# A vision tower kernel: the maxima of seven heads sent by ACT's own queue, sums normalised a head earlier, no padding columns

## The chip, the cores and the metric

One Trainium2 chip, one core. The metric is the device time of one execution in microseconds, the median of three runs. Five engines work side by side, each with its own instruction queue, and meet at semaphores: TensorE (PE; its weight loads are listed as PEld), VectorE (DVE), ScalarE (ACT), GpSimd (POOL) and SyncE (SP), which in this kernel only issues DMA transfers.

## The reference

Sixteen images of 5 x 49 = 245 tokens with 192 features go through two transformer layers with a local mask, one causal attention layer with low-rank corrections of its weights, and an 8-bit feed-forward layer. Attention is what matters here (12 heads of 16 features):

```python
for l in range(2):
    xn = _ln(h, ln1_w[l], ln1_b[l])
    qkv = (xn @ qkv_w[l].T).reshape(B, N, 3, H, hd)
    attn = jnp.einsum('bhnd,bhmd->bhnm', q, k) * (scale * temp[l])
    attn = jnp.where(mask[None, None], attn, -1000000000.0)
    attn = jax.nn.softmax(attn, axis=-1)
    o = jnp.einsum('bhnm,bhmd->bhnd', attn, v)          # heads put side by side again
    h = h + o @ proj_w[l].T + proj_b[l]
    xm = _ln(h, ln2_w[l], ln2_b[l])
    h = h + gelu(xm @ fc1_w[l].T + fc1_b[l]) @ fc2_w[l].T + fc2_b[l]
h = h + causal_attention_lora(_layernorm(h))             # the third attention layer
h = h + quantised_feed_forward(_layernorm(h))
```

The softmax subtracts the maximum of each row of scores before the exponential.

## The kernel before

The stages follow each other: patch embedding; attention and MLP of layer 0; attention and MLP of layer 1; the causal attention (called layer 2 here); the feed-forward. The token count 245 is padded to `NP` = 256, in two tiles of 128.

Attention runs as a pipeline of steps. Step n works on five images at once: the scores, exponentials and sums of image n; the maxima of image n+1; queries, keys and values of image n+2 and n+1; the normalised input of image n+3; the projection of image n-1. Steps -1 and 0 and the last four are written out, steps 1 to 12 are a loop. Each engine runs the same step from its own list, in an order written out by hand: `slot(hd)` on TensorE and `slots(...)` on ACT and DVE are one head, 0 to 11, with other work between them.

What one head does: TensorE multiplies keys and queries once for the maxima (`max_product`, L1151, tile `max_scores`), DVE reduces them to one maximum for each row (`maxima`, L839; L842 and L843 in the causal layer). One image later TensorE multiplies them again the other way round (`prob_product`, L1181, tile `prob_scores`), ACT takes the exponential twice (L613 in 32 bits, L616 or L619 in 16 bits), GpSimd forms the low half (L488, L491), and TensorE multiplies with the values three heads later (`attend`, L1202, into `attended` or `turn`).

The maximum is subtracted by the second product itself: one partition of the query tile, `qT[MAXROW]`, holds the negative maxima. They get there by this path, for a first group of heads (g = 0: `FIRST` = 8 heads) and a second one (g = 1: the other four):

- `set_max` (DVE, L849) writes the scaled maxima of the group into `offset`, when the last head of the group is reduced;
- `max_turn` (TensorE, L1165) transposes them into a bank, for g = 1 the one that holds the sums of the image before, so that it waits until `normalise` (DVE, L862 and L864) has read these;
- `max_row` (DVE, L857) copies the result into `offset_row`;
- `row_of_maxima` (SP, L424) issues the DMA that writes it into `qT`. The first product of the group, `prob_product` of head 0 or of head `FIRST`, waits for its landing (`max_in`).

SP issues all transfers of the pipeline from one queue, in this order in step n: `spread` of image n+1 for g = 1, the row of maxima of image n for g = 1, `save` of image n+2 (L406, L407), `spread` of image n+2 for g = 0 (L417), the row of maxima of image n+1 for g = 0. `save` writes queries and keys of the image (high and low halves, `stage_hi`, `stage_lo`) to memory, when ACT (`qk_high`, L597 and L599) and DVE (`qk_low`, L822 and L825) have split them. `spread` waits for the save to land and reads it back in six transfers, three into `qT` and three into `kT`; `max_product` of head 0 or of head `FIRST` waits for all six (`qk_in`). DVE's `max_row` for g = 0 comes behind head 9, that for g = 1 behind head 4.

ACT's list in the second half of a step is: heads 4 and 5, `o_high`, `values`, heads 6 and 7, half of `norm_apply`, head 8, its other half, head 9, `x_high`, heads 10 and 11. ACT issues no DMA.

Before the first product of image 0 in each layer TensorE runs 24 products of constants (`warm`, L1056); they too stand behind the wait for the row.

`turn_x` (L1061) transposes activations with four products over 128 rows. `x_high`, `o_high`, `qk_high` (ACT), `x_out`, `o_out`, `qk_low` (DVE) and `turned_product` (TensorE, L1104) work on 256 columns for each half, padding included; `xT`, `oT`, `stage_hi` and `stage_lo` are the tiles.

## Time and profile before

| | |
|---|---|
| median of 3 runs | 1467.48 us (1461.39 to 1468.34) |
| the profiled execution: its own time | 1470.12 us |
| the profiled execution: its span, first to last instruction | 1468.3 us |
| mean granted TensorE clock over the span | 0.893 of full speed |
| TensorE products busy | 1143.9 us (78%) |
| DVE busy | 897.1 us (61%) |
| ACT busy | 843.8 us (57%) |
| GpSimd busy | 757.3 us (52%) |
| moved by DMA | 74.35 MB, mean 51 GB/s |

The attention of layer 0 runs from about 140 to 410 us, that of layer 1 from 560 to 820, that of layer 2 from 990 to 1275. Instructions that issue a DMA are not counted as busy. In rows in order of time the columns are start (us), duration (us; of merged instructions from the first start to the last end), engine, line, operation, output <- input, shape, count, and in brackets the idle time of the engine before it and what ended it.

### The profile page before, as it was taken

How to read it: one execution, taken by the hardware profiler on the slowest of the kernel's cores; microseconds unless marked ns; L12 is line 12 of the kernel's file. 1: busy time of each engine (PE TensorE's matmuls, PEld its weight loads, DVE VectorE, ACT ScalarE, POOL GpSimd, SP SyncE). 2: the span in 40 equal slices, each digit the busy share in tenths (PEclk: the TensorE clock that was granted, in tenths of full speed). 3: DMA queues.
4: the chain of work that ended last, by engine and by line, in shares of the span. 5: the costliest groups of instructions: out<-in, count | busy, mean ns of one | idle time of the engine just before them, and what ended most of it. 6: DMA issues, size and time to landing. Idle time of an engine off the chain costs nothing. (4 is left out here: it accounts for less than half of the span.)

```text
span 1468.3 us, 42772 instructions
## 1 busy us (share of the span) xinstructions
PE 1143.9 (78%) x15133; PEld 977.4 (67%) x15133; DVE 897.1 (61%) x2279; ACT 843.8 (57%) x1867; POOL 757.3 (52%) x932
## 2 busy tenths in 40 slices
PE   3776788888879996888888879987899998633660
PEld 2655677777768885677777768876788887512250
DVE  3542567777734444677777344435677777467986
ACT  2432467877744343677777533434677787542862
POOL 3332356767656551666766545533667676721030
PEclk9887789999989998999999779998999999855875
DMA  7442111221100001122122000001121222100002
GB/s 230 158 139 70 55 56 54 72 63 54 56 2 0 0 0 55 57 64 67 58 65 68 6 1 0 0 27 53 54 59 54 63 64 61 32 27 1 0 1 82
DMA packets 121009, 74.35 MB, mean 51 GB/s; under 512 B 14523, under 2 KB 117693, under 8 KB 120932
## 3 DMA queue, kind: packets, MB, share of 16 engines
q1 hardware_dynamic: 120932, 73.33, 16.8%
q8 instruction: 48, 0.79, 0.2%
q14 instruction: 29, 0.24, 0.1%
HBM read 51.09 MB, written 21.88 MB: 50 GB/s over the span
## 5 line engine op out<-in xcount | busy, mean ns | idle before, releaser
L488 POOL TENSOR_TENSOR prob_parts<-probs,prob_parts 128x352 f16<-128x352 f32 x384 | 324.1, 851 | 190.9 <-ACT prob_parts L616 190.4
L613 ACT ACTIVATE probs<-prob_scores 128x352 f32<-128x352 f32 (+1 forms) x576 | 277.1, 481 | 212.9 <-PE prob_scores L1181 208.7
L839 DVE TENSOR_REDUCE row_max<-max_scores 128x2 f32<-128x352 f32 x384 | 199.7, 521 | 157.2 <-PE max_scores L1151 156.0
L1181 PE MATMUL prob_scores<-qT,kT 128*128 128x176 f16 (+2 forms) x1152 | 187.4, 245 | 44.3 <-DMA qT<-offset_row 39.1
L491 POOL TENSOR_TENSOR prob_parts<-probs,prob_parts 128x384 f16<-128x384 f32 x192 | 173.9, 913 | 91.5 <-ACT prob_parts L619 88.9
L1151 PE MATMUL max_scores<-kT,qT 128*128 128x176 f16 (+2 forms) x1152 | 190.1, 248 | 16.2 <-DMA kT<-qk_saved 14.3
L616 ACT ACTIVATE prob_parts<-prob_scores 128x352 f16<-128x352 f32 x384 | 181.8, 473 | 0.0
L1104 PE MATMUL work<-xT,qkv_w 96*128 96x256 f16 (+1 forms) x864 | 135.3, 300 | 4.4 <-DVE xT L803 4.4
L514 POOL TENSOR_TENSOR pixel_parts<-hid,pixel_parts 128x490 f16<-128x490 f32 x96 | 113.9, 1214 | 45.9 <-DVE pixel_parts L936 45.9
L1202 PE MATMUL turn<-v,prob_parts 128*128 128x17 f16 x3168 | 123.3, 171 | 6.0 <-POOL prob_parts L488 3.0
L1202 PEld LDWEIGHTS turn<-v,prob_parts 128*128 128x128 f16 x3168 | 118.1, 96 | 14.7 <-POOL prob_parts L488 7.3
L1202 PEld LDWEIGHTS attended<-v,prob_parts 128*128 128x128 f16 x3168 | 120.1, 97 | 11.6 <-POOL prob_parts L488 6.9
L1202 PE MATMUL attended<-v,prob_parts 128*128 128x17 f16 x3168 | 124.1, 171 | 3.5 <-POOL prob_parts L488 2.4
L1151 PEld LDWEIGHTS max_scores<-kT,qT 128*128 128x128 f16 x1152 | 105.7, 100 | 24.3 <-DMA kT<-qk_saved 14.9
L1181 PEld LDWEIGHTS prob_scores<-qT,kT 128*128 128x128 f16 x1152 | 83.8, 96 | 52.5 <-ACT prob_parts L616 29.5
L1329 PE MATMUL work<-fc_w,pixel_parts 128*128 128x192 f16 x1080 | 103.2, 252 | 1.3 <-DVE h L816 1.3
L1104 PEld LDWEIGHTS work<-xT,qkv_w 96*128 96x128 f16 (+1 forms) x864 | 90.4, 107 | 19.4 <-DVE xT L803 4.9
L842 DVE TENSOR_REDUCE row_max<-max_scores 128x1 f32<-128x128 f32 x192 | 55.0, 286 | 78.2 <-PE max_scores L1151 77.1
L579 ACT ACTIVATE xn<-h,shift,rstd 128x192 f32 (+1 forms) x160 | 86.2, 562 | 27.2 <-DVE shift L795 27.2
L1031 PE MATMUL work<-patch_w,pixel_parts 128*128 128x192 f16 x576 | 63.3, 274 | 45.3 <-DVE row_bias L709 25.3
L1329 PEld LDWEIGHTS work<-fc_w,pixel_parts 128*128 128x128 f16 x1080 | 94.2, 100 | 3.4 <-DVE h L816 2.0
L619 ACT ACTIVATE prob_parts<-prob_scores 128x384 f16<-128x384 f32 x192 | 95.6, 498 | 0.0
(227 smaller groups left out, 2292.2 us busy)
## 6 DMA issues: line engine op xcount, KB each, us to landing
qk_saved<-stage_hi SPq DMA_DIRECT2D x48, 192.0 KB, 2.1
qk_saved<-stage_lo SPq DMA_DIRECT2D x48, 192.0 KB, 2.3
qT<-qk_saved SPq DMA_DIRECT2D x144, 64.0 KB, 2.4
kT<-qk_saved SPq DMA_DIRECT2D x144, 64.0 KB, 2.6
pixels<-in_pixels SPq DMA_DIRECT2D x8, 768.0 KB, 5.0
hid<-in_pixels SPq DMA_DIRECT2D x8, 768.0 KB, 6.1
qT<-qk_saved SPq DMA_DIRECT2D x144, 32.0 KB, 1.8
kT<-qk_saved SPq DMA_DIRECT2D x144, 32.0 KB, 1.8
```

What stands on the lines that cost most here:

```text
L488: pool.tensor_tensor(local_view(lo), probs[hd % PB][:, 0:2 * WIDE].rearrange("p (a c) -> p a c", a=2), local_view(hi), ALU.subtract).then_ ...
L491: pool.tensor_tensor(lo[:, 0:3 * P], probs[hd % PB][:, :], hi[:, 0:3 * P], ALU.subtract).then_inc(probs_lo, 1)
L514: pool.tensor_tensor(hid_parts[b][:, 1, 2 * g:2 * g + 2, 0:N], hid[b][:, 2 * g:2 * g + 2, 0:N], hid_parts[b][:, 0, 2 * g:2 * g + 2, 0:N], ...
L613: act.activation(probs[hd % PB][:, 0:width], scores[:, 0:width], ACT.Exp, scale=1 / SS).then_inc(exp_done, 1)
L616: act.activation(local_view(hi), scores[:, 0:2 * WIDE].rearrange("p (a c) -> p a c", a=2), ACT.Exp, scale=1 / SS).then_inc(exp_done, 1)
L619: act.activation(hi[:, 0:3 * P], scores[:, 0:3 * P], ACT.Exp, scale=1 / SS).then_inc(exp_done, 1)
L839: dve.tensor_reduce(row_max[b][:, :, hd], scores[:, 0:2 * WIDE].rearrange("p (t k) -> p t k", t=2), AX.X, ALU.max).then_inc(max_done, 1)
L1104: last = pe.matmul(dst, lhsT=qkv_w[l][0:rows, c, w, tile * P:(tile + 1) * P], rhs=xT[b][0:rows, c, x, :], start=(c == 0 and x == 0 and w = ...
L1151: last = pe.matmul(dst[:, at:at + n], lhsT=qT[b][:, hd, t * P:(t + 1) * P], rhs=kT[b][:, hd, k:k + n], start=(l < DEPTH), stop=True, skip_ ...
L1181: last = pe.matmul(dst[:, at:at + w], lhsT=kT[b][:, hd, t * P:(t + 1) * P], rhs=qT[b][:, hd, q:q + w], start=(l < DEPTH), stop=True, skip_ ...
L1202: last = pe.matmul(out[:, t, hd, :], lhsT=pr[:, x, col:col + P], rhs=v[b][:, w, kt, hd, :], start=first_part, stop=True, skip_group_check= ...
L1329: pe.matmul(dst, lhsT=hid_parts[b][:, x, c, t * P:(t + 1) * P], rhs=fc2_w[l][:, c, w, :], start=(c == 0 and x == 0 and w == 0), stop=False)
```

## The change

- `FIRST` is 7: the first group has seven heads, the second five. DVE's `set_max` for g = 0 comes behind head 6 and not 7, TensorE's `max_turn` for g = 0 ahead of slot 8 and not behind it, DVE's `max_row` for g = 0 behind head 8 and not 9.
- The row of maxima for g = 0 is issued by ACT, on ACT's own DMA queue, behind its head 9 (`early_maxima`). SP keeps the row for g = 1, at its old place (`late_maxima`).
- `normalise` comes behind DVE's head 2 and not 3, ahead of both `qk_low`; `max_turn` for g = 1 comes behind slot 3, ahead of the first half of `values`, and not behind slot 4. DVE's `max_row` for g = 1 stays behind head 4. `norm_shift` comes ahead of head 5, `o_out` ahead of head 7 behind `set_max`.
- The transposes, copies, subtractions and products named above work on 245 columns of 256. The padding of `xT`, `oT`, `stage_hi` and `stage_lo` is set to zero once, by seven more memsets on DVE at the start.

```diff
--- before.py
+++ after.py
@@ -48,7 +48,7 @@
 STACK = 3 * HD
 MAXROW = STACK
 MASK0 = 64
-FIRST = 8
+FIRST = 7
 BAR = 2.0 ** 15
 SIDE = 15
 REACH = 3
@@ -417,24 +417,21 @@
                     sp.dma_start(t[b][at * HD:(at + 1) * HD, heads, :],
                                  rows.rearrange("(h d) n -> d h n", d=HD)).then_inc(qk_in[g], 16)
 
-        def row_of_maxima(l, m, b, g):
-
-            sp.wait_ge(max_out, count(l, 2, m, g + 1))
-            heads = (slice(0, FIRST), slice(FIRST, HEADS))[g]
-            sp.dma_start(qT[b][MAXROW:MAXROW + 1, heads, :].rearrange("a h (t q) -> a (h t) q", q=P),
-                         offset_row[g][:, :]).then_inc(max_in[g], 16)
+        def late_maxima(l, m, b):
+
+            sp.wait_ge(max_out, count(l, 2, m, 2))
+            sp.dma_start(qT[b][MAXROW:MAXROW + 1, FIRST:HEADS, :].rearrange("a h (t q) -> a (h t) q", q=P),
+                         offset_row[1][:, :]).then_inc(max_in[1], 16)
 
         for l in range(DEPTH + 1):
             def step(n, b):
                 if within(n + 1):
                     spread(l, n + 1, 1 - b, 1)
                 if within(n):
-                    row_of_maxima(l, n, b, 1)
+                    late_maxima(l, n, b)
                 if within(n + 2):
                     save(l, n + 2, b)
                     spread(l, n + 2, b, 0)
-                if within(n + 1):
-                    row_of_maxima(l, n + 1, 1 - b, 0)
 
             save(l, 0, 0)
             spread(l, 0, 0, 0)
@@ -570,7 +567,7 @@
 
         def turned_halves(place, t):
 
-            return (place[0:C, :].rearrange("p (c n) -> p c n", c=2), t[0:C, :, 0, :])
+            return (place[0:C, :].rearrange("p (c n) -> p c n", c=2)[:, :, 0:N], t[0:C, :, 0, 0:N])
 
         def norm_apply(stage, n, b, t):
             s = norms[stage]
@@ -594,10 +591,16 @@
                 act.wait_ge(qk_mm, count(l, 2, m, i + 1))
                 need(act, qk_saved, count(l, 2 * 16, m, -2 * 16))
                 if i == 0:
-                    act.activation(stage_hi[b][:, 2, :], work[1][:, 0:NP], ACT.Copy).then_inc(qk_hi, 1)
+                    act.activation(stage_hi[b][:, 2, 0:N], work[1][:, 0:N], ACT.Copy).then_inc(qk_hi, 1)
                 else:
-                    act.activation(stage_hi[b][:, 0:2, :], work[0][:, :].rearrange("p (c n) -> p c n", c=2),
+                    act.activation(stage_hi[b][:, 0:2, 0:N], work[0][:, :].rearrange("p (c n) -> p c n", c=2)[:, :, 0:N],
                                    ACT.Copy).then_inc(qk_hi, 1)
+
+            def early_maxima(m, b):
+
+                act.wait_ge(max_out, count(l, 2, m, 1))
+                act.dma_start(qT[b][MAXROW:MAXROW + 1, 0:FIRST, :].rearrange("a h (t q) -> a (h t) q", q=P),
+                              offset_row[0][:, :]).then_inc(max_in[0], 16)
 
             def values(m, b):
                 act.wait_ge(v_mm, count(l, 1, m, 1))
@@ -647,6 +650,8 @@
                 if has_x:
                     norm_apply(x_stage, x_image, 1 - b, 1)
                 slots(9)
+                if has_next:
+                    early_maxima(next_one, 1 - b)
                 if has_x:
                     x_high(x_stage, x_image, 1 - b)
                 slots(10, 11)
@@ -760,8 +765,12 @@
                                      ALU.subtract).then_inc(w_lo, 1)
             return steps
 
-        for ones_row in (xT[0], xT[1], oT):
-            dve.memset(ones_row[C:C + 1, :, :, :], 1.0)
+        for turned in (xT[0], xT[1], oT):
+            dve.memset(turned[0:C, :, :, N:NP], 0.0)
+            dve.memset(turned[C:C + 1, :, :, :], 1.0)
+        for b in (0, 1):
+            dve.memset(stage_hi[b][:, :, N:NP], 0.0)
+            dve.memset(stage_lo[b][:, :, N:NP], 0.0)
         patch_low(0, 0)
         steps = prepare(0, 1)
         constants()
@@ -800,15 +809,14 @@
             s = norms[stage]
             dve.wait_ge(xT_hi, count(s, 1, n, 1))
             place = x_place(stage, n)
-            dve.tensor_tensor(xT[b][0:C, :, 1, :], place[0:C, :].rearrange("p (c n) -> p c n", c=2),
-                              xT[b][0:C, :, 0, :], ALU.subtract).then_inc(xT_ready, 1)
+            dve.tensor_tensor(xT[b][0:C, :, 1, 0:N], place[0:C, :].rearrange("p (c n) -> p c n", c=2)[:, :, 0:N], xT[b][0:C, :, 0, 0:N], ALU.subtract).then_inc(xT_ready, 1)
 
         def attention(l, following):
             stage = att_stage[l]
 
             def o_out(n):
                 dve.wait_ge(oT_hi, count(l, 1, n, 1))
-                dve.tensor_tensor(oT[0:C, :, 1, :], work[0][0:C, :].rearrange("p (c n) -> p c n", c=2), oT[0:C, :, 0, :],
+                dve.tensor_tensor(oT[0:C, :, 1, 0:N], work[0][0:C, :].rearrange("p (c n) -> p c n", c=2)[:, :, 0:N], oT[0:C, :, 0, 0:N],
                                   ALU.subtract).then_inc(oT_ready, 1)
 
             def residual(n):
@@ -819,11 +827,11 @@
             def qk_low(m, b, i):
                 dve.wait_ge(qk_hi, count(l, 2, m, i + 1))
                 if i == 0:
-                    dve.tensor_tensor(stage_lo[b][:, 2, :], work[1][:, 0:NP], stage_hi[b][:, 2, :],
+                    dve.tensor_tensor(stage_lo[b][:, 2, 0:N], work[1][:, 0:N], stage_hi[b][:, 2, 0:N],
                                       ALU.subtract).then_inc(qk_lo, 1)
                 else:
-                    dve.tensor_tensor(stage_lo[b][:, 0:2, :], work[0][:, :].rearrange("p (c n) -> p c n", c=2),
-                                      stage_hi[b][:, 0:2, :], ALU.subtract).then_inc(qk_lo, 1)
+                    dve.tensor_tensor(stage_lo[b][:, 0:2, 0:N], work[0][:, :].rearrange("p (c n) -> p c n", c=2)[:, :, 0:N],
+                                      stage_hi[b][:, 0:2, 0:N], ALU.subtract).then_inc(qk_lo, 1)
 
             def v_low(m, b):
                 dve.wait_ge(v_ready, count(l, 1, m, 1))
@@ -883,32 +891,32 @@
                 if has_norm:
                     norm_stats(*image_of(far), 1 - b)
                 slots(2)
-                if has_ahead:
-                    qk_low(ahead, b, 0)
-                slots(3)
                 if has_done:
                     normalise(done, 1 - b)
                 if isinstance(n, int) and n == IMAGES and following:
                     following["high"]()
-                slots(4)
+                if has_ahead:
+                    qk_low(ahead, b, 0)
+                slots(3)
                 if has_ahead:
                     qk_low(ahead, b, 1)
+                slots(4)
                 if has_current:
                     max_row(n, b, 1)
-                slots(5)
                 if has_norm:
                     norm_shift(*image_of(far), 1 - b)
-                slots(6)
+                slots(5, 6)
+                if has_next:
+                    set_max(next_one, 1 - b, 0)
                 if has_done:
                     o_out(done)
                 slots(7)
                 if has_next:
-                    set_max(next_one, 1 - b, 0)
                     v_low(next_one, 1 - b)
-                slots(8, 9)
+                slots(8)
                 if has_next:
                     max_row(next_one, 1 - b, 0)
-                slots(10)
+                slots(9, 10)
                 if has_norm:
                     x_out(*image_of(far), 1 - b)
                 slots(11)
@@ -1057,9 +1065,10 @@
 
         def turn_x(place, src, done):
             for c in range(2):
-                for t in range(2):
-                    last = pe.transpose(place[0:C, c * NP + t * P:c * NP + (t + 1) * P],
-                                        src[:, t * D + c * C:t * D + (c + 1) * C], ident32[:, :])
+                for t, n in enumerate((P, N1)):
+                    at = c * NP + t * P
+                    last = pe.transpose(place[0:C, at:at + n], src[0:n, t * D + c * C:t * D + (c + 1) * C],
+                                        ident32[0:n, 0:n])
             last.then_inc(done, 1)
 
         def affine(dst, left, t, weights, lo, hi):
@@ -1101,7 +1110,7 @@
 
                 for c in range(2):
                     for x, w, rows in parts(C + c):
-                        last = pe.matmul(dst, lhsT=qkv_w[l][0:rows, c, w, tile * P:(tile + 1) * P], rhs=xT[b][0:rows, c, x, :],
+                        last = pe.matmul(dst, lhsT=qkv_w[l][0:rows, c, w, tile * P:(tile + 1) * P], rhs=xT[b][0:rows, c, x, 0:N],
                                          start=(c == 0 and x == 0 and w == 0), stop=(c == 1 and x == 1))
                 return last
 
@@ -1115,15 +1124,15 @@
                             pe.wait_ge(h_ready, IMAGES)
                     elif isinstance(m, int) and m == 1:
                         pe.wait_ge(qk_lo, count(l, 2, 0, 1))
-                    turned_product(work[1][:, 0:NP], b, 2).then_inc(qk_mm, 1)
+                    turned_product(work[1][:, 0:N], b, 2).then_inc(qk_mm, 1)
                     return
                 if i == 1:
                     need(pe, h_ready, count(stage, 1, m, -3) if not isinstance(m, int) or m >= 4 else
                          count(stage, 1, 0, -1))
                     need(pe, qk_lo, count(l, 2, m, 0))
-                    turned_product(work[0][:, 0:NP], b, 0)
+                    turned_product(work[0][:, 0:N], b, 0)
                 else:
-                    turned_product(work[0][:, NP:2 * NP], b, 1).then_inc(qk_mm, 1)
+                    turned_product(work[0][:, NP:NP + N], b, 1).then_inc(qk_mm, 1)
 
             def values(m, b, t):
                 if t == 0:
@@ -1251,11 +1260,11 @@
                 if last:
                     pe.wait_ge(max_done, count(l, HEADS, n, HEADS))
                     following["ahead"](3)
+                if has_current:
+                    max_turn(n, b, 1)
                 if has_next:
                     values(next_one, 1 - b, 0)
                 slot(4)
-                if has_current:
-                    max_turn(n, b, 1)
                 if has_next:
                     values(next_one, 1 - b, 1)
                 slot(5)
@@ -1265,9 +1274,9 @@
                 if last:
                     following["ahead"](6)
                 slot(7)
-                slot(8)
                 if has_next:
                     max_turn(next_one, 1 - b, 0)
+                slot(8)
                 if has_done:
                     project(done, 0)
                 slot(9)
```

## Rows read from the trace of the kernel before

**Rows 1.** Busy time by stretch of the span: steady steps of layers 0 and 2.

```profile
core 0: us, PE busy (x) PEld busy (x) DVE busy (x) ACT busy (x) POOL busy (x), PEclk, DMA share, GB/s
...
213.00:388.00 175.00, 150.00 (x2686) 133.79 (x2683) 131.75 (x320) 134.20 (x342) 120.63 (x155) 0.98 0.21 63
...
1060.00:1255.00 195.00, 177.55 (x2745) 159.74 (x2746) 146.63 (x475) 150.56 (x364) 138.34 (x163) 1.00 0.20 59
```

**Rows 2.** Who waited for whom: us in total, times, longest us.

```profile
PE prob_scores L1181 <- DMA qT<-offset_row: 39.1, 30, 2.7
...
PE prob_scores L1085 <- DMA qT<-offset_row: 13.8, 14, 2.8
...
PE prob_scores L1056 <- DMA qT<-offset_row: 13.0, 3, 4.5
```

**Rows 3.** TensorE in order of time, one steady step of layer 0.

```profile
233.39 0.32 PE L1181 MATMUL prob_scores<-qT,kT 128*128 128x176 f16 x2 [1.16 <-DMA qT<-offset_row]
233.60 0.32 PE L1151 MATMUL max_scores<-kT,qT 128*128 128x176 f16 x2
233.76 0.82 PE L1104 MATMUL work<-xT,qkv_w 96*128 96x256 f16 x6
...
239.25 0.22 PE L1165 MATMUL turn<-ident,offset 128*8 128x128 f16 x1 [0.41 <-DVE o L864]
...
241.87 0.31 PE L1181 MATMUL prob_scores<-qT,kT 128*128 128x176 f16 x2
...
243.00 0.33 PE L1181 MATMUL prob_scores<-qT,kT 128*128 128x176 f16 x2 [0.17 <-ACT prob_parts L616]
...
249.05 0.32 PE L1181 MATMUL prob_scores<-qT,kT 128*128 128x176 f16 x2 [1.15 <-DMA qT<-offset_row]
249.28 0.32 PE L1151 MATMUL max_scores<-kT,qT 128*128 128x176 f16 x2
```

**Rows 4.** SP's DMA issues in order of time, the same step.

```profile
240.28 0.67 SPq L424 DMA_DIRECT2D qT<-offset_row  x1
...
245.37 1.38 SPq L417 DMA_DIRECT2D kT<-qk_saved  x3
246.86 0.53 SPq L424 DMA_DIRECT2D qT<-offset_row  x1
```

**Rows 5.** The last of the step's six spread transfers, alone.

```profile
DMA to landing us min/median/max: 2.4/2.4/2.4
```

**Rows 6.** DVE in order of time, the same step.

```profile
245.88 0.20 DVE L857 COPY offset_row<-turn 16x128 f16<-16x128 f16 x1
```

**Rows 7.** ACT in order of time, the same step.

```profile
240.56 0.46 ACT L613 ACTIVATE probs<-prob_scores 128x352 f32<-128x352 f32 x1 [0.84 <-PE prob_scores L1181]
...
245.64 0.46 ACT L616 ACTIVATE prob_parts<-prob_scores 128x352 f16<-128x352 f32 x1
```

**Rows 8.** SP's issues for g = 0: images 0, 1, 4, 14 of layer 0.

```profile
156.72 0.63 SPq L424 DMA_DIRECT2D qT<-offset_row  x1
...
176.59 0.55 SPq L424 DMA_DIRECT2D qT<-offset_row  x1
...
231.22 0.54 SPq L424 DMA_DIRECT2D qT<-offset_row  x1
...
387.61 0.54 SPq L424 DMA_DIRECT2D qT<-offset_row  x1
```

**Rows 9.** Busy time, an early step of layer 0; columns as in rows 1.

```profile
196.00:200.00 4.00, 2.90 (x28) 2.37 (x29) 0.78 (x2) 1.02 (x3) 1.08 (x2) 0.66 0.20 55
```

**Rows 10.** DVE in order of time, ahead of the first step of layer 0.

```profile
153.41 0.20 DVE L857 COPY offset_row<-attended 16x128 f16<-16x128 f16 x1
```

**Rows 11.** DVE in order of time, ahead of the first step of layer 2.

```profile
1001.36 0.20 DVE L857 COPY offset_row<-attended 16x128 f16<-16x128 f16 x1
```

**Rows 12.** SP in order of time, at the same place.

```profile
1003.68 0.53 SPq L424 DMA_DIRECT2D qT<-offset_row  x1
```

**Rows 13.** DVE in order of time, at the start of the kernel.

```profile
7.99 1.22 DVE L703 TENSOR_TENSOR pixel_parts<-pixels,pixel_parts 128x1024 f16<-128x1024 f32 x1 [3.91 <-ACT pixel_parts L544]
```

## The prediction

> **What bounds the kernel now.** I read the busy time by stretch first [rows 1]. In the steady attention steps TensorE is busy 150 of 175 us, ACT 134, DVE 132, at a granted clock of 0.98 or more: no engine is full, TensorE is nearest, so its idle time is the question. The list of waits [rows 2] gives the largest single answer: its score products wait for the row of maxima, 39.1 + 13.8 + 13.0 = 65.9 us of 1470.
>
> Then one step in order of time [rows 3]. The first product of an image starts at 233.39, that of the next at 249.05: 15.66 us, with 1.15 idle at its end. The reader is to see who is late. DVE has copied the row at 245.88 + 0.20 = 246.08 [rows 6], but SP issues it only at 246.86, behind its six `spread` transfers [rows 4]; TensorE starts 2.19 us after the issue. So 0.78 of the 1.15 is SP's queue.
>
> What decides the size is one line lower. `max_scores` of the next image follows at 249.28 [rows 3], and it waits for those six transfers. The last of them is issued two thirds into its group of three, 245.37 + 0.92 = 246.29 [rows 4], and lands 2.4 us later [rows 5], at 248.69. The two transfers land nearly together; with the row gone from SP, the other is still there.
>
> **The change part by part.** (a) *The row from ACT, steady steps.* DVE copies one head earlier; ACT reaches the issue behind head 9, at the latest when it has ended, 245.64 + 0.46 = 246.10 [rows 7], against 246.86. The copy is done before that, so ACT does not wait for it. Then the first product starts by 248.3. The maxima product cannot start before about 248.8 (248.69 and 0.1 for the start) where it now starts at 249.28: 0.48 us sooner. Its own chain (queries and keys, split, save, spread) gets shorter by the padding: eighteen products that take 3 x 0.82 us now [rows 3], of which 11/256 is 0.1. DVE's copy for g = 1, which SP's save stands behind, keeps the same work ahead of it and moves by nothing. Upper end 0.58 us a step.
>
> Lower end: ACT's issue falls between SP's spreads (now until 246.75 [rows 4]), and no row shows two queues issuing at once. If they take turns, each spread behind it is late by one issue, 0.53 to 0.67 [rows 4], and the gain is nothing. SP takes 1.38/3 = 0.46 us for 64 KB and 0.53 for the 4 KB of the row [rows 4], so an issue is mostly handling in the queue, not bytes, and two queues should do that side by side: I take 0.45. The Trainium skill says otherwise (Perfetto Trace Analysis, "DMA Instruction — HWDGE (DVE, Sync)"): the descriptor generator is shared by two sequencers and locked for exclusive use; by that this term falls away and the sum below ends 15 us higher. No run yet shows which holds.
>
> The loop has ten steps from 231.22 to 387.61 in layer 0 [rows 8], 15.64 each; with the next one, 11 in each local layer, and 12 in layer 2, which waits at the same place [rows 2]. 34 x 0.45 = 15.3 us (0 to 20).
>
> (b) *The early steps.* The first three intervals of layer 0 take (231.22 - 176.59)/3 = 18.21 us [rows 8], 2.57 more than the steady ones, because the clock falls behind the longer wait there: 0.66 granted over 196 to 200 us [rows 9], a mix of the 1.2 and 2.4 GHz levels; it did not fall behind waits of 1.15. The pattern stands in layer 1 with three and in layer 2 with two steps: eight, some 21 us. A slow step makes the save late, so the spread and the row, so the next wait is long again. The change shortens that wait but does not remove it, since the spread stays. I take one slow step less in each layer, 3 x 2.57 = 7.7, and 0.45 for the other five, 2.3: 10.0 (0 to 25).
>
> (c) *The first step of each layer.* Before image 0, SP is inside the spread of image 1: the copy ends at 153.61 [rows 10], the issue is at 156.72 [rows 8]; in layer 2, 1001.56 [rows 11] and 1003.68 [rows 12]. 3.11 and 2.12 sooner, layer 1 between them: 7.8. ACT has no exponentials there. The copy itself comes a head earlier; against that, the row now lands beside six spreads in flight, and if it shares its way with two of them that is 2 x 0.46 later [rows 4], 2.8 in three layers. I let the two cancel and take 7.8 (5 to 10), inside the 13.0 us of waiting [rows 2].
>
> (d) *Seven heads.* The row for g = 1 is needed one head sooner, at the product of 241.87 instead of 243.00 [rows 3], but SP issues it no sooner than 240.28 [rows 4]. With the 2.19 of the other row it lands at 242.47: a new wait of 0.6 us. It had landed by 243.00, so at most 1.13. Costed at nothing, because ACT is busy without a gap from 240.56 on [rows 7] and reaches head 7 late anyway; without that cover it costs 0.6 a step, and SP's spread, not this, still sets the step's end.
>
> (e) *`normalise` a head sooner, `max_turn` of g = 1 before slot 4.* TensorE's 0.41 us there [rows 3] stays: both ends move by about a head. Nothing, 0.1 either way. Behind the waiting transpose are `values` and slot 4, whose maxima DVE needs for its copy; DVE is still splitting keys then.
>
> (f) *ACT's queue.* One issue a step, 0.53 to 0.67 if it costs ACT what it costs SP [rows 4]. Behind it stand `x_high` and heads 10 and 11; the product of the next head 0 needs head 10. ACT has (175 - 134)/11.2 = 3.6 us idle a step [rows 1], at the step's start, so the delay ends there. Nothing; 0.1 to 0.2 if not.
>
> (g) *Padding elsewhere and seven memsets.* Shorter copies and transposes off the chain: nothing. The memsets, some 40 columns each, fall into DVE's 3.91 us of waiting for the first pixels [rows 13]; without that cover, at the 0.20 us of a 128-column copy [rows 6], 1.4 us once.
>
> Sum: 15.3 + 10.0 + 7.8 = 33.1 off the profiled execution's 1470.1, 1437.0. That execution lies 2.6 above the median of the runs, so 1434.
>
> **The rivals.** *The queues take turns*: SP's spreads behind ACT's issue are late by it and lose what the row gained. Term a goes, b is halved, c stays: 1467.5 - 5 - 7.8 = 1455. For it: the issue falls right among the spreads. Against: issue time does not follow bytes. 0.17. The Trainium skill's rule of the locked generator is this rival.
>
> *The spread is not what comes next.* If it lands earlier, as the first steps shift everything, the whole 1.15 goes: 34 x 1.15 = 39, all slow steps recover, 21, and 8: 1399. Against: the 248.69 above. 0.09.
>
> *Slower: the new wait at head 7 drops the clock.* At 0.6 us it is harmless; if the row for g = 1 takes the 1.13 it may, TensorE idles there as long as at the step's end before, and is idle again at `max_turn` and at the step's end. Deciding point: idle stretches above the 1.15 that the clock has stood. Each step that loses the clock costs 2.57; in half of the 34, 44, less the 8 of term c: 1503. For it: the margin is thin. Against: 0.6 is likelier, and the old, longer wait is gone. 0.11.
>
> *Nothing to measure*: some turns, some clock loss, 1460 to 1475. 0.09.
>
> **How the numbers follow.** My forecast, 1434 with its own range 1418 to 1450, gets 0.54. A measurement of this kernel tells about 0.5% from no change, 7 us. Faster by more: 0.54 + 0.17 + 0.09 = 0.80; within it 0.09; slower 0.11. The range that leaves out no more than two in ten goes from 1403 (a part of the second rival) to 1464 (the turns, and a part of the last).
>
> **What would show it.** Right: the waits on the row almost vanish, and `max_scores` waits for `kT<-qk_saved` instead, once a step; steps of 15.1 to 15.3 us; the clock at full after one or two early steps; the first constant products 2 to 3 us sooner. SP's spread cadence of 0.46 us unbroken where ACT issues: the first rival falls; one interval of 1 us: it stands. Wrong would be: steps of 15.6 with the wait only renamed; no wait left at all; or a granted clock under 0.9 in the steady stretch.

## The result and the profile after

The changed kernel takes 1431.58 us (median of 4 runs, 1428.89 to 1433.14) against 1467.91 for the kernel before on the same chip (4 runs, 1461.39 to 1468.63): a ratio of 0.9756, 95% interval 0.973 to 0.9782. The forecast was 1434.

The waits, as in [rows 2] (us in total, times, longest us). The row's 65.9 us have become 9.5 + 7.1 and some 4, and a new name is on top. Of its 40.2, 13.5 are waits at the starts of layers 0 and 1, where the kernel before waited 14.3 too.

```profile
PE max_scores L1160 <- DMA kT<-qk_saved: 40.2, 29, 8.8
...
PE work L1070 <- ACT xn L576: 17.9, 39, 0.9
...
PE prob_scores L1190 <- DMA qT<-offset_row: 9.5, 28, 2.1
...
PE prob_scores L1064 <- DMA qT<-offset_row: 7.1, 3, 3.1
```

The steady stretches of layers 0 and 2, columns as in [rows 1]: the granted clock stays at full.

```profile
205.00:365.00 160.00, 139.84 (x2577) 126.00 (x2576) 121.07 (x307) 126.95 (x324) 114.22 (x148) 1.00 0.22 63
1025.00:1195.00 170.00, 162.39 (x2478) 143.51 (x2475) 132.24 (x433) 137.25 (x331) 124.74 (x149) 1.00 0.21 63
```

TensorE in order of time, one steady step of layer 0, to be read against [rows 3]:

```profile
250.07 0.33 PE L1160 MATMUL max_scores<-kT,qT 128*128 128x176 f16 x2 [0.50 <-DMA kT<-qk_saved]
...
254.50 0.22 PE L1174 MATMUL turn<-ident,offset 128*10 128x128 f16 x1 [0.37 <-DVE o L872]
...
258.68 0.32 PE L1190 MATMUL prob_scores<-qT,kT 128*128 128x176 f16 x2 [0.24 <-DMA qT<-offset_row]
...
261.68 0.63 PE L1070 MATMUL work<-ident,xn 128*96 128x128 f32 x4 [0.55 <-ACT xn L576]
...
265.41 0.32 PE L1160 MATMUL max_scores<-kT,qT 128*128 128x176 f16 x2 [0.93 <-DMA kT<-qk_saved]
```

The first product of the next image no longer waits; `max_scores` behind it does, for the spread. The other engines in the same step, first SP's issues, then ACT, then DVE:

```profile
256.72 0.75 SPq L423 DMA_DIRECT2D qT<-offset_row  x1
257.80 0.39 SPq L406 DMA_DIRECT2D qk_saved<-stage_hi  x1
258.25 0.47 SPq L407 DMA_DIRECT2D qk_saved<-stage_lo  x1
260.57 1.27 SPq L417 DMA_DIRECT2D qT<-qk_saved  x3
261.88 1.66 SPq L417 DMA_DIRECT2D kT<-qk_saved  x3
```

```profile
261.03 0.76 ACTq L602 DMA_DIRECT2D qT<-offset_row  x1
261.04 0.59 ACT L576 ACTIVATE xn<-h,shift,rstd 128x192 f32 x1
261.48 0.50 ACT L616 ACTIVATE probs<-prob_scores 128x352 f32<-128x352 f32 x1
```

```profile
255.42 0.67 DVE L833 TENSOR_TENSOR stage_lo<-work,stage_hi 128x490 f16<-128x490 f32 x1 [0.31 <-ACT stage_hi L596]
256.49 0.20 DVE L865 COPY offset_row<-turn 10x128 f16<-10x128 f16 x1
...
260.75 0.20 DVE L865 COPY offset_row<-turn 14x128 f16<-14x128 f16 x1
```

Of the 1.66 us of SP's last group the first issue takes 0.72 and each of the others 0.43, so the last spread is issued at 263.12. It lands 2.17 us later, at 265.29, and `max_scores` starts at 265.41, 0.12 behind the landing, as it does in every steady step of layer 0. ACT's issue at 261.03 follows the copy's end, 260.95, at once. SP's second group of three, 1.38 us in [rows 4], now takes 1.45 to 1.67 in the ten steady steps of layer 0, 1.61 in the mean.

DVE's copies of the row mark each step, so they cut the time into phases. Layer 0 after the change:

```profile
145.84 0.20 DVE L865 COPY offset_row<-attended 14x128 f16<-14x128 f16 x1
160.83 0.20 DVE L865 COPY offset_row<-turn 10x128 f16<-10x128 f16 x1
226.07 0.20 DVE L865 COPY offset_row<-turn 10x128 f16<-10x128 f16 x1
363.29 0.20 DVE L865 COPY offset_row<-attended 10x128 f16<-10x128 f16 x1
391.86 0.21 DVE L865 COPY offset_row<-attended 10x128 f16<-10x128 f16 x1 [2.04 <-PE attended L1174]
```

From the first copy for g = 0 to the first for g = 1 is the first step, 15.0 us; then four early intervals, 65.2; nine steady ones, 137.2; the last two, 28.6. Layer 1 is cut alike; layer 2 has three early and ten steady intervals. Summed over the three layers, from one profiled execution each, with some of the experiments told below:

| us | first steps | early, 11 | steady, 28 | last, 6 | sum |
|---|---|---|---|---|---|
| before | 47.4 | 195.7 | 445.5 | 87.9 | 776.5 |
| after | 40.8 | 185.1 | 434.1 | 83.5 | 743.4 |
| ACT's issue alone | 41.6 | 190.9 | 442.8 | 86.6 | 761.9 |
| order alone | 46.6 | 186.3 | 443.6 | 86.5 | 763.0 |
| save ahead of the late row | 38.0 | 174.1 | 422.7 | 79.6 | 714.4 |
| both rows by ACT | 40.4 | 173.7 | 421.8 | 81.1 | 717.0 |
| the same, old middle | 42.5 | 177.7 | 445.5 | 83.3 | 748.9 |

The change takes 33.1 us out of attention: 6.6 + 10.6 + 11.4 + 4.4, rounded. The other 4.3 of the two profiled spans' 37.4 lie outside. The profiled execution of before reached its first copy at 153.41 [rows 10], that of every kernel built since between 144.8 and 148.1, the one with nothing but `FIRST` changed among them (146.92); so some 6 us there are not the change, and the stages behind it gave some 3 of that back.

### The profile page after: what moved, and what is told of

It is laid out like the page before. It is cut to its first block and busy times, and to the rows that moved or that the text cites. A ratio compares the mean times of both kernels' runs of the same rounds, so it can differ in the third digit from the quotient of the medians.

```text
span 1430.9 us, 42761 instructions
## 1 busy us (share of the span) xinstructions
PE 1127.1 (79%) x15133; PEld 964.6 (67%) x15133; DVE 885.6 (62%) x2286; ACT 843.3 (59%) x1867; POOL 757.4 (53%) x932
## 5 line engine op out<-in xcount | busy, mean ns | idle before, releaser
L1160 PE MATMUL max_scores<-kT,qT 128*128 128x176 f16 (+2 forms) x1152 | 188.0, 246 | 41.6 <-DMA kT<-qk_saved 40.2
L1190 PE MATMUL prob_scores<-qT,kT 128*128 128x176 f16 (+2 forms) x1152 | 186.6, 244 | 10.6 <-DMA qT<-offset_row 9.5
L1113 PE MATMUL work<-xT,qkv_w 96*128 96x245 f16 (+1 forms) x864 | 124.3, 284 | 4.3 <-DVE xT L812 4.3
L1113 PEld LDWEIGHTS work<-xT,qkv_w 96*128 96x128 f16 (+1 forms) x864 | 86.2, 103 | 13.7 <-DVE xT L812 4.9
```

The source lines that it names most:

```text
L1113: last = pe.matmul(dst, lhsT=qkv_w[l][0:rows, c, w, tile * P:(tile + 1) * P], rhs=xT[b][0:rows, c, x, 0:N], start=(c == 0 and x == 0 and w ...
L1160: last = pe.matmul(dst[:, at:at + n], lhsT=qT[b][:, hd, t * P:(t + 1) * P], rhs=kT[b][:, hd, k:k + n], start=(l < DEPTH), stop=True, skip_ ...
L1190: last = pe.matmul(dst[:, at:at + w], lhsT=kT[b][:, hd, t * P:(t + 1) * P], rhs=qT[b][:, hd, q:q + w], start=(l < DEPTH), stop=True, skip_ ...
```

## The experiments

**Which chain sets the step's end.** My theory: the spread, and ahead of it in SP's queue the late row that waits for DVE's copy for g = 1. Two kernels move that row out of the save's way. (before on this chip, for the first four kernels: 1465.26)

```diff
-                if within(n):
-                    late_maxima(l, n, b)
                 if within(n + 2):
                     save(l, n + 2, b)
+                if within(n):
+                    late_maxima(l, n, b)
+                if within(n + 2):
                     spread(l, n + 2, b, 0)
```

> The changed kernel with SP's save of image n+2 issued ahead of the row for the last five heads of image n. If SP's spread sets the end of the steady step, as the trace of after says (max_scores waits 0.93 us for it), the save starts about 1.4 us sooner and the step loses 0.5 to 1 us, though the row for the last heads is 0.6 later: 1398 to 1416 us. If the step is bound by ACT or TensorE and the wait only stands where there was time anyway: 1428 to 1435 us. If the later row costs more than the earlier save gives: above 1435 us.

1404.55 us (ratio 0.961, 0.9562 to 0.9658). The steady step of layer 0 falls from 15.25 to 14.68. Its waits and steady stretch: the spread is gone from the steady steps (two waits are left, at the starts of layers 0 and 1), and the late row is next, with 0.75 to 0.80 us in each steady step of layer 0.

```profile
PE prob_scores L1191 <- DMA qT<-offset_row: 26.1, 30, 3.3
...
PE max_scores L1161 <- DMA kT<-qk_saved: 14.2, 2, 8.7
```

```profile
215.00:345.00 130.00, 115.77 (x2172) 106.61 (x2170) 103.21 (x260) 108.47 (x275) 97.40 (x125) 1.00 0.23 67
```

The second kernel gives the late row to ACT too, behind head 5 of the current image:

```diff
+            def late_maxima(m, b):
+                act.wait_ge(max_out, count(l, 2, m, 2))
+                act.dma_start(qT[b][MAXROW:MAXROW + 1, FIRST:HEADS, :]...,
+                              offset_row[1][:, :]).then_inc(max_in[1], 16)
...
                 slots(4, 5)
+                if has_current:
+                    late_maxima(n, b)
```

> The changed kernel with the row for the last five heads issued by ACT too, behind its head 5, so that SP issues save and spread alone. If the spread sets the step's end: the save 1.4 us sooner, the row for the last heads 0.3 later: 1396 to 1412 us. If issuing on ACT has a price of its own (0.75 us of ACT for each issue, in its busy stretch): 1415 to 1430 us. If the step is bound elsewhere: 1428 to 1435 us.

1400.77 us (0.9588, 0.9533 to 0.9643), the lowest of all, though its interval overlaps that of the kernel above. SP's save, in order of time, against DVE's split that it needs:

```profile
251.56 0.38 SPq L406 DMA_DIRECT2D qk_saved<-stage_hi  x1
```

```profile
250.68 0.67 DVE L833 TENSOR_TENSOR stage_lo<-work,stage_hi 128x490 f16<-128x490 f32 x1 [0.20 <-ACT stage_hi L588]
251.86 0.20 DVE L865 COPY offset_row<-turn 10x128 f16<-10x128 f16 x1
```

The save follows the split by 251.56 - 251.35 = 0.21 us and no longer asks for the copy; in the changed kernel it came 257.80 - 256.09 = 1.71 behind it, after the copy and the row's issue. Both kernels show that in the changed one SP's queue order sets the step.

**The parts.** The row for g = 0 put back on SP behind the spread, all else as changed:

```diff
                     spread(l, n + 2, b, 0)
+                if within(n + 1):
+                    sp.wait_ge(max_out, count(l, 2, n + 1, 1))
+                    sp.dma_start(qT[1 - b][MAXROW:MAXROW + 1, 0:FIRST, :]...,
+                                 offset_row[0][:, :]).then_inc(max_in[0], 16)
...
-                if has_next:
-                    early_maxima(next_one, 1 - b)
```

> The changed kernel with one part undone: the row of maxima for the first seven heads is issued by SP again, behind the spread; the earlier copies, normalise and the 245 columns stay. If the gain comes from the row leaving SP's queue: 1456 to 1466 us, the first product of each image waits for the row again, about 1 us a step. If it comes from the earlier copies and normalise or from the padding: 1431 to 1440 us.

1449.21 us (0.9891, 0.9831 to 0.9952), between the two: somewhat under half of the gain stays. The other way round, the kernel before with only the issue moved:

```diff
-                if within(n + 1):
-                    row_of_maxima(l, n + 1, 1 - b, 0)
...
                 slots(9)
+                if has_next:
+                    early_maxima(next_one, 1 - b)
```

> The kernel before with one part done alone: the row for its first eight heads is issued by ACT behind head 9. If the row leaving SP's queue is the gain: 1433 to 1441 us, the steady steps of layer 0 near 15.3 us, with max_scores waiting for the spread. If the order and the padding are the gain: 1462 to 1468 us.

1449.42 us (0.9901, 0.9873 to 0.993): again between the two. Its trace shows what it lacks. A steady step, DVE, ACT, then TensorE:

```profile
298.69 0.20 DVE L863 COPY offset_row<-turn 16x128 f16<-16x128 f16 x1
```

```profile
298.92 0.53 ACTq L603 DMA_DIRECT2D qT<-offset_row  x1
299.51 0.59 ACT L583 ACTIVATE xT<-work 96x512 f16<-96x512 f32 x1 [0.60 <-DVE offset_row L863]
```

```profile
301.64 0.32 PE L1187 MATMUL prob_scores<-qT,kT 128*128 128x176 f16 x2 [0.93 <-ACT prob_parts L620]
```

ACT issues 0.03 us behind the copy's end, 298.89, where SP was 0.78 late. But the issue now falls among SP's spreads, and the row takes 2.60 us from issue to landing; in the kernel before, issued behind them, it took 2.07. So it lands at 301.52, and TensorE starts 0.12 behind it, at 301.64. The profile names ACT's `prob_parts` for this wait, but the product needs ACT's exponentials only up to head 10, which are done at 300.81; in all the steady steps of layer 0 it starts 0.12 us behind the row's landing. From the copy's end to the landing pass 2.60 us in the mean of the steady steps of layer 0, 2.79 before; in layer 2 it is 2.49 against 2.45. The steady steps follow: 15.41 us against 15.59, and 16.55 against 16.46. Without the earlier copy the row still ends the step.

Five kernels, in three sets of runs on three chips, each set with the kernel before beside it, take the rest apart. For the padding, all the edits of this kind and the memsets, alone and taken out:

```diff
-                              xT[b][0:C, :, 0, :], ALU.subtract).then_inc(xT_ready, 1)
+            ..., xT[b][0:C, :, 0, 0:N], ALU.subtract).then_inc(xT_ready, 1)
```

> The kernel before with the padding columns left out and the memsets added, nothing else. Theory (as predicted, padding shortens the chain by about 0.1 us a step): 3 us and a little from early steps, 1459 to 1465. Rival (the 16 us that the change kept with the row back on SP are mostly padding): 1449 to 1455.

> The changed kernel with all 256 columns as before and without the seven memsets; row from ACT, seven heads and the new order kept. Theory (padding is worth 0.1 us a step): 1433 to 1438. Rival (padding is most of what the change is worth without ACT's issue): 1442 to 1449.

1461.9 (0.9961, 0.9941 to 0.998) and 1436.98 (0.9785, 0.9755 to 0.9816; the change 0.9756): about 4 to 6 us, as the theory of both had it, though the intervals are nearly as wide. For the order, with both rows on SP and 256 columns, first the whole of it, then two pieces: `FIRST` alone, and `FIRST` with the copy for the next image a head earlier on DVE and TensorE.

```diff
-FIRST = 8
+FIRST = 7
...
-                slots(8, 9)
+                slots(8)
                 if has_next:
                     max_row(next_one, 1 - b, 0)
-                slots(10)
+                slots(9, 10)
...
-                slot(8)
                 if has_next:
                     max_turn(next_one, 1 - b, 0)
+                slot(8)
```

> The changed kernel without ACT's issue and without the padding part: seven heads and the new order alone, the row for g = 0 behind SP's spread as before. Theory (nothing in the order reaches the step's end while SP's queue holds the row; its worth shows only in a few early steps): 1455 to 1466, steady steps 15.5 to 15.6 us in the local layers. Rival (the order by itself is most of the 16 us that the change kept with the row back on SP): 1448 to 1454.

> The kernel before with seven heads for the first row and nothing else: SP issues both rows where it did. Theory (the worth of the order without ACT's issue, 17 us, needs the earlier copy; the number of heads alone moves only which heads wait for which row): 1460 to 1469. Rival (it is the smaller first group that helps): 1448 to 1456.

> The kernel before with seven heads and the copy of g = 0 a head earlier (set_max, max_row and max_turn for the next image), the middle of the step in the old order, all 256 columns, both rows by SP. Theory (the earlier copy of g = 0 is what the order is worth without ACT): 1446 to 1454. Rival (the new middle, with normalise and the second split a head earlier, is what it is worth): 1457 to 1467.

1449.03 (0.9887, 0.986 to 0.9914): the theory fell, the order alone is worth some 17 us. Seven heads alone 0.9984 (0.9962 to 1.0005, 1458.98 us), nothing; with the earlier copy 0.9945 (0.9919 to 0.9972, 1453.04 us), 8 us. The 1453.04 lies in the theory's range, but the kernel before took only 1461.65 on that chip, so the size is midway between theory and rival; by difference, across two chips, the middle adds the other half. By the table, 9.4 of order alone's 13.5 us in attention are in the early steps, only 1.9 in the 28 steady ones.

**The middle of the step.** `normalise`, the second split of the keys, `norm_shift` and `max_turn` for g = 1 in the old order, first in the changed kernel, then with both rows on ACT:

```diff
-                if has_done:
-                    normalise(done, 1 - b)
                 if has_ahead:
                     qk_low(ahead, b, 0)
                 slots(3)
+                if has_done:
+                    normalise(done, 1 - b)
+                slots(4)
                 if has_ahead:
                     qk_low(ahead, b, 1)
-                slots(4)
...
-                if has_current:
-                    max_turn(n, b, 1)
                 if has_next:
                     values(next_one, 1 - b, 0)
                 slot(4)
+                if has_current:
+                    max_turn(n, b, 1)
```

> The changed kernel with the middle of the step in the old order: normalise behind head 3, the second split of the keys and norm_shift a head later, the transpose for g = 1 behind slot 4's values; row from ACT, seven heads, earlier copy of g = 0 and the padding as changed. Theory (as predicted, this part is worth nothing): 1429 to 1436. Rival (an earlier split and transpose bring the save and so the spread forward): 1438 to 1448, steps 0.3 to 0.5 us longer.

> The changed kernel with both rows issued by ACT and the middle of the step in the old order. Theory (with no row ahead of SP's save the second split of the keys, a head later in the old order, is what starts the save, and the new order begins to pay): 1402 to 1412, against 1401 with the new order. Rival (the order of the middle is worth nothing here either): 1395 to 1403.

1428.07 us (0.9719, 0.9686 to 0.9752) beside the change's 0.9756: worth nothing there, within the noise. But 1430.33 (0.9772, 0.974 to 0.9804) with both rows on ACT, against 0.9588: worth some 27 us, more than either side expected. TensorE, DVE and ACT in one of its steps, then busy times, columns as in [rows 1], of a stretch behind the wait of 226.88 and of about one step each:

```profile
258.18 0.32 PE L1191 MATMUL prob_scores<-qT,kT 128*128 128x176 f16 x2 [1.31 <-DMA qT<-offset_row]
```

```profile
254.89 0.20 DVE L865 COPY offset_row<-turn 10x128 f16<-10x128 f16 x1
```

```profile
255.51 0.72 ACTq L600 DMA_DIRECT2D qT<-offset_row  x1
```

```profile
229.00:232.00 3.00, 2.85 (x29) 2.42 (x27) 0.85 (x2) 2.53 (x7) 1.70 (x2) 0.50 0.21 59
240.00:255.00 15.00, 12.99 (x247) 11.91 (x244) 11.35 (x29) 12.30 (x31) 10.91 (x15) 1.00 0.23 66
255.00:271.00 16.00, 14.35 (x253) 13.16 (x250) 11.50 (x30) 12.45 (x31) 11.05 (x15) 0.89 0.21 62
```

The late row is issued 0.42 us behind its copy, and TensorE starts 2.67 behind the issue; with `max_turn` after slot 4 that is too late for head 7. It is not the save that binds, as my theory had it, but the row. And the clock has a part in it. TensorE waits 1.31 to 1.33 us at head 7 in every steady step of layer 0, and behind five of the nine the granted clock falls to half (1.2 GHz) for about 3 us. Of the 18 steady steps of layers 0 and 1, eight take 15.1 us and ten 15.9 to 16.2. Of the 23.7 us that the steady steps lose by the table against both rows by ACT, some 9 are this difference; the rest came at full clock.

The changed kernel with the old middle shows one thing more. The body of the loop holds two steps, and in every second one ACT's issue falls here a little later into SP's first group. SP, then ACT, in two steps that follow each other:

```profile
248.59 1.37 SPq L417 DMA_DIRECT2D kT<-qk_saved  x3
...
263.57 1.69 SPq L417 DMA_DIRECT2D kT<-qk_saved  x3
```

```profile
247.83 0.76 ACTq L602 DMA_DIRECT2D qT<-offset_row  x1
...
262.74 0.76 ACTq L602 DMA_DIRECT2D qT<-offset_row  x1
```

SP's first groups begin at 247.28 and 262.26. An issue 0.55 us behind the beginning leaves the second group at 1.37, one 0.48 behind lengthens it to 1.69, and over the nine steady steps of layer 0 those of the first kind take 14.97 us, those of the second 15.24. In the changed kernel the two steps whose group took only 1.45 and 1.46 are the shortest of the nine too, 15.11 and 15.07.

**Do the queues take turns?** ACT's row in two issues instead of one:

```diff
-                act.dma_start(qT[b][MAXROW:MAXROW + 1, 0:FIRST, :]...,
-                              offset_row[0][:, :]).then_inc(max_in[0], 16)
+                for lo, hi in ((0, 4), (4, FIRST)):
+                    act.dma_start(qT[b][MAXROW:MAXROW + 1, lo:hi, :]...,
+                                  offset_row[0][2 * lo:2 * hi, :]).then_inc(max_in[0], 16)
```

> The changed kernel, with ACT's row of seven heads issued as two DMAs (four and three heads) instead of one. Theory (queues partly take turns: beside ACT's one issue SP's following group of three took 1.66 us instead of 1.38): a second issue delays the keys' spread by about 0.28 us more, in some 34 steps 9 us: 1438 to 1443. Rival (the 1.66 is not ACT's doing, issue time is each queue's own): no change, 1428 to 1435, and the group behind it stays at 1.66 or less.

1442.87 us (0.9828, 0.9797 to 0.9858). SP's issues and ACT's in one steady step:

```profile
264.21 1.27 SPq L417 DMA_DIRECT2D qT<-qk_saved  x3
265.52 1.86 SPq L417 DMA_DIRECT2D kT<-qk_saved  x3
```

```profile
264.68 0.68 ACTq L603 DMA_DIRECT2D qT<-offset_row  x1
265.39 0.70 ACTq L603 DMA_DIRECT2D qT<-offset_row  x1
```

The second group goes from 1.61 to 1.89 in the mean of the steady steps of layer 0 (1.86 to 1.92), and the step from 15.25 to 15.52, still ended by the spread: `max_scores` starts 0.12 behind its landing. As the theory had it: an issue of ACT costs SP's spread some 0.25 us.

## Why the prediction was right, point by point

- **What bounds it.** Right: the spread is next, and `max_scores` starts 0.12 us behind its landing. A shorter way to it through SP's queue is worth another 21 to 25 us, by the ratios.
- **(a) The row from ACT, steady steps.** 15.3 said; 11.4 + 4.4 = 15.8 measured, 0.34 a step in layer 0, 0.49 in layer 2. In layer 0 it came about differently from the 0.45 that I took: the 0.58 of the upper end less about 0.25 for the queues gives 0.33. By the trace the room was a little smaller: the last spread of before landed at 248.76 and not 248.69, and the start takes 0.12, so 0.40 to gain, 0.50 with the padding, and less the queues 0.25 to 0.27. Why layer 2 gains more, though one of SP's issues there is lengthened alike (0.68 to 0.76 instead of 0.43), is not shown. Both ends hold a part of the truth; I had the two queues work side by side. And the issue alone brings only 2.7 in the 28 steady steps: without the earlier copy the row, slowed among the spreads, still lands last. I took that copy as given and didn't price it.
- **(b) The early steps.** 10.0 said, 10.6 measured. The size was right, the cause not shown: I put it down to the shorter wait that ACT's issue leaves, but the order alone, with the row on SP, takes 9.4 and the issue alone 4.8. These steps hang on the clock and on one execution each: seven heads alone, no faster than before, takes 191.7 in them, 4.0 less. How each part shortens them stays open.
- **(c) The first steps.** 7.8 said, 6.6 measured; ACT's issue alone gives 5.9, the order alone 0.8. So it is the issue; all kernels with this row on SP take 46.6 to 51.3 here, all with it on ACT 38.0 to 43.1. The row does land later beside six spreads, as I allowed for: in layer 0 the copy begins at 145.84, ACT issues at 146.08 and TensorE starts at 149.94, 3.86 behind the issue instead of 2.19; in layers 1 and 2 it is 3.29 and 2.54. Against the 2.11, 2.15 and 2.21 of the kernel before that is 3.2 us in three layers, where I allowed for 2.8; so the constant products start 1.3 to 1.8 us sooner behind the copy, not 2 to 3.

```profile
146.08 1.40 ACTq L602 DMA_DIRECT2D qT<-offset_row  x1
```

```profile
149.94 1.46 PE L1064 MATMUL prob_scores<-causal_prob,identb 128*128 128x256 bf16 x6 [3.08 <-DMA qT<-offset_row]
```

- **(d) Seven heads.** A new wait of 0.6 forecast, 0.24 seen at 258.68, and the spread's wait behind it takes it up. Right.
- **(e) The middle.** Nothing, as said, and TensorE's 0.41 is still 0.37. That holds for this change only: some 8 us without ACT's issue, by difference, and some 27 with both rows on ACT. A wait that I did not name came: the transposes of `xn` wait 0.55 for ACT; the spread's wait behind them, 0.93, is longer.
- **(f) ACT's queue.** Nothing, as said, but for another reason than the idle time at the step's start. ACT's issue at 261.03 runs while three activations that stand ahead of it in ACT's list, from 261.04 on, are still to come, and is over before `x_high`, the next behind it, could start.
- **(g) Padding and memsets.** Nothing forecast beyond the 0.1 a step that stands in the upper end of (a), 3.4 us in 34 steps; 4 to 6 us measured, with 3 us to either side. The memsets are done at 4.96 and DVE still waits 3.03 us for the first pixels:

```profile
4.87 0.09 DVE L773 MEMSET stage_lo<- 128x33 f16 x1
7.99 1.23 DVE L708 TENSOR_TENSOR pixel_parts<-pixels,pixel_parts 128x1024 f16<-128x1024 f32 x1 [3.03 <-ACT pixel_parts L541]
```

- **The rivals.** *The queues take turns* is true by about 0.25 of the 0.53 to 0.67 us, and so did not decide. The sign that I named for it came out between the two: in SP's cadence of 0.46 one interval, from 261.88 to 262.65, is 0.77 and not 1. By the Trainium skill (Perfetto Trace Analysis, "DMA Instruction — HWDGE (DVE, Sync)"), the descriptor generator is locked for exclusive use by an issue until all its descriptors are made, and the time that the profiler shows for an issue holds the wait for that lock. The trace agrees in so far as SP's next issue takes 0.72 us instead of 0.43; it does not show which part of that is such a wait. *Spread not next* fell with the 40.2 us of waiting for it. *The clock drops at head 7* fell for this change, whose wait there is 0.24; with the save ahead of the late row it is 0.75 to 0.80 in the steady steps of layer 0, and the clock stays at 1.00. But the mechanism is real: with both rows on ACT and the old middle the wait is 1.31 to 1.33, and the clock falls in ten of 18 steps, at 0.8 to 1.1 us each and not the 2.57 that I took.

The terms were off by +0.5, +0.6 and -1.2 us, and the last two intervals of each layer, counted among the steady ones in (a), gave 0.73 each. That the sum of attention meets 33.1 is in part luck: the intervals behind the slow clock alone differ by 2 us from step to step.

## What to carry to other kernels

Look one line below the largest wait: what the next instruction waits for bounds what the removal can bring, and here it gave the size of a steady step's gain to some 0.1 us. Then follow that second wait up its queue: the row that waits for DVE ahead of SP's save was worth two thirds as much as the whole change. A part that is worth nothing in one kernel (the middle of the step) can be what another part needs, so parts are tried together as well as alone. And where the profile names an engine for a wait of several semaphores, look up in the kernel what the instruction really needs: in the kernel with the issue alone moved, the name was wrong, and the constant 0.12 us behind the landing told what the wait was for.

## What the hardware showed that was not expected

A DMA that ACT issues runs beside the activations that stand ahead of it in ACT's list, and holds up those behind it. In the changed kernel it stands behind head 9, but it is issued at 261.03, before the activations of 261.04, 261.48 and 261.82, which all stand ahead of it. The first one behind it is `x_high`:

```profile
262.35 0.58 ACT L582 ACTIVATE xT<-work 96x490 f16<-96x490 f32 x1
```

The issue was over at 261.79, and ACT idles for 0.02 us ahead of 262.35. With ACT's issue alone moved, ACT has nothing left ahead of it: it is done at 298.91, the issue takes 0.53 from 298.92, and `x_high` starts 0.05 behind its end. The profile puts the 0.60 of idle time down to the copy, but that had ended at 298.89; nearly all of it is the issue. With the row in two issues ACT idles 0.16 to 0.23 us at this place in the steady steps of layer 0. Neither ends the step.

The issue of the row does not follow its size. With eight heads, 16 rows of `offset_row`, it takes 0.53 to 0.55 us in the steady steps of layer 0, on SP and on ACT; with seven heads, 14 rows, 0.76 on ACT and 0.78 to 0.80 on SP.

Two queues that issue at once disturb each other with a delay. The group of SP's that is under way keeps its time (1.27 us around ACT's issue at 261.03), and in layer 0 the first issue of the next one is longer (0.72 instead of 0.43). With ACT's issue alone moved, it falls at 298.92 into SP's second group, which begins at 298.17; that takes its 1.38 and nothing stands right behind it to be delayed:

```profile
298.17 1.38 SPq L417 DMA_DIRECT2D kT<-qk_saved  x3
```

An earlier issue is therefore not always the better one: in the changed kernel with the old middle, 0.07 us later against SP's group was enough to leave SP's spread at its time in every second step, and those steps are 0.27 us shorter.
